# Cross attention scores in five passes for two chunks, with operand parts moved to the other half of the partitions

**Profile.** How to read it: one execution, slowest core, us unless ns; L and a number is a source line. 1 busy time by engine, 2 the same in 40 slices (tenths; PEclk the granted TensorE clock), 3 DMA queues, 4 the chain that set the end, 5 groups by cost and what they waited for, 6 DMA issues and landing times. The chain is left out here.

```text
span 2223.0 us, 41275 instructions; the slowest of 8 cores (2203.7 to 2223.0 us)
## 1 busy us (share of the span) xinstructions
PE 1830.7 (82%) x16390; PEld 1545.2 (70%) x16390; DVE 1263.7 (57%) x2592; ACT 1002.8 (45%) x1794; POOL 681.0 (31%) x585
## 2 busy tenths in 40 slices
PE   5999985997999979699999999999577545336787
PEld 4888873775889869588888888888456324325674
DVE  3555546764377756566776767767112399433551
ACT  2333323664778734366666666666122122012541
POOL 2191007883888732222122221221101022011200
PEclk9999996998999989699999999999656666556796
DMA  2000002320212000311222112220200200002100
GB/s 57 1 1 1 1 3 112 131 100 23 70 53 69 21 2 1 80 46 62 64 64 60 53 60 64 64 61 26 82 1 7 69 26 11 0 19 43 50 10 13
DMA packets 48914, 93.56 MB, mean 42 GB/s; under 512 B 13050, under 2 KB 31766, under 8 KB 48720
## 3 DMA queue, kind: packets, MB, share of 16 engines
q1 hardware_dynamic: 37066, 84.54, 12.2%
q10 hardware_dynamic: 11658, 6.39, 1.2%
HBM read 90.72 MB, written 0.20 MB: 41 GB/s over the span
## 5 line engine op out<-in xcount | busy, mean ns | idle before, releaser
L1987 ACT ACTIVATE x_sc<-x_sc 125x896 f32<-125x896 f32 x216 | 207.0, 958 | 246.2 <-DVE x_sc L2055 241.3
L1880 PE MATMUL ps<-x_tok,x_sc 125*64 125x97 f32 x6912 | 315.0, 250 | 0.0
L1880 PEld LDWEIGHTS ps<-x_tok,x_sc 125*64 125x64 f32 x6912 | 295.2, 138 | 17.7 <-issue 14.1
L2055 DVE TENSOR_TENSOR x_sc<-x_sc,ps 125x896 f32<-125x896 f32 x216 | 218.7, 1080 | 73.7 <-PE ps L1861 73.7
L1982 ACT COPY x_sc<-ps 125x448 f32<-125x448 f32 x432 | 201.8, 555 | 11.3 <-PE ps L1848 9.2
L1948 POOL TENSOR_TENSOR x_diag<-ident,x_negmax 112x448 fp32r<-112x448 f32 x36 | 33.6, 933 | 552.1 <-DVE x_negmax L2047 552.1
L1846 PE MATMUL ps<-x_q_high,x_k_high 96*125 96x448 f32 x432 | 171.1, 396 | 23.4 <-ACT x_sc L1982 20.7
L368 ACT ACTIVATE a_expo<-a_expo 112x448 f32<-112x448 f32 x112 | 64.7, 577 | 254.4 <-DVE a_expo L390 254.4
L2038 DVE TENSOR_TENSOR x_top<-x_top,x_sc 125x896 f32<-125x896 f32 x144 | 157.3, 1092 | 19.4 <-ACT x_sc L1982 4.8
L1363 POOL TENSOR_TENSOR f_h_low<-f_h,f_h_high 128x448 fp32r<-128x448 f32 x128 | 154.4, 1229 | 34.1 <-ACT f_h_high L1399 32.4
L208 POOL TENSOR_SCALAR stat<-moments 112x4 f32<-112x4 f32 (+1 forms) x42 | 9.6, 229 | 505.3 <-DVE moments L195 505.3
(11 more groups left out here) (486 smaller groups left out, 4102.9 us busy)
## 6 DMA issues: line engine op xcount, KB each, us to landing
x_tok<-in_ctx SPq DMA_DIRECT2D x36, 568.4 KB
x_kT<-in_ctxT SPq DMA_DIRECT2D x36, 562.5 KB
x_raw<-in_ctx SPq DMA_DIRECT2D x32, 568.4 KB
f_gates<-gate_rows SPq DMA_DIRECT2D x8, 896.0 KB
f_w<-in_L_ffn_ew SPq DMA_DIRECT2D x12, 256.0 KB
f_raw<-in_L_ffn_WfcT SPq DMA_DIRECT2D x10, 256.0 KB
f_raw<-in_L_ffn_WprojT SPq DMA_DIRECT2D x10, 256.0 KB
x_top_tok<-in_ctx SPq DMA_DIRECT2D x4, 568.4 KB
```

The lines of the kernel that those rows point to most:

```text
L1880: last = nc.tensor.matmul(mixed_of[SIDE * j:SIDE * j + SIDE, k, 0:DC + 1], sc[:, n % 2, c, at:at + SIDE], tok[:, n % CONTEXTS, c, :], star ...
L1987: nc.scalar.activation(part, part, ACT.Exp).then_inc(s["probs"], 1)
L2055: nc.vector.tensor_tensor(part, part, under(g.ps[0:LP, SHIFTS, 0:R], CE), ALU.add).then_inc(s["shifted"], 1)
```

**Timings so far.**

| | us or share |
|---|---|
| time, median of 3 runs | 2228.17 |
| profiled execution: time; span of its slowest core, which the profile shows | 2224.76; 2223.0 |
| TensorE matmuls busy over the span | 1830.7 (82%) |
| ScalarE busy over the span | 1002.8 (45%) |
| from 1300 to 1400 us (layer 1's cross attention): TensorE, VectorE, ScalarE busy | 97.82, 70.92, 65.49 |
| granted TensorE clock from 1300 to 1400 us | 1.00 |
| L1846, L1847, L1848, the three score matmuls, 432 each, busy | 171.1, 163.2, 163.7 |
| L1982, ScalarE copies of scores, 432, busy | 201.8 |

**Reference program.**

```python
q = (x @ Wq).reshape(B, S, HEADS, DIM_HEAD).transpose(0, 2, 1, 3)
k = (context @ Wk).reshape(B, L, HEADS, DIM_HEAD).transpose(0, 2, 1, 3)
v = (context @ Wv).reshape(B, L, HEADS, DIM_HEAD).transpose(0, 2, 1, 3)
attn = jnp.einsum('bhsd,bhld->bhsl', q, k) * scale      # 8 heads of 64
attn = jax.nn.softmax(attn, axis=-1)
out = jnp.einsum('bhsl,bhld->bhsd', attn, v)
return out.transpose(0, 2, 1, 3).reshape(B, S, INNER) @ Wo + bo
```

**Modification.** In each pair of chunks, the two matmuls of high keys by low queries contract 64 rows instead of 96: one reads partitions 0 to 63, the next 64 to 127, into two banks. For this SyncE copies, within SBUF, the first 64 rows of the odd chunks' high keys and of the low queries to partitions 64 to 127 of new tiles (`k_odd`, `q_odd`). The 32 rows that are left are copied to partitions 96 to 127 of the high keys and high queries, so that the matmul of high by high contracts 128 rows. The scores are issued by pairs: six matmul instructions as before, two with 64 rows, two with 128, two with 96. A pair waits for both of its banks.

```diff
@@ -1780,8 +1780,12 @@
     CE = LC // EXPS
     EARLY = 4
     HALF = H // 2
-    q_high, q_low = (sb(f"{name}_{n}", [DC, 2, TB, H, S], F32R) for n in ("q_high", "q_low"))
-    k_high, k_low = (sb(f"{name}_{n}", [DC, 2, LC, LP], F32R) for n in ("k_high", "k_low"))
+    FRONT, REST = slice(0, 64), slice(64, 128)
+    LATE, SPARE = slice(64, DC), slice(DC, 128)
+    q_high, q_odd = (sb(f"{name}_{n}", [128, 2, TB, H, S], F32R) for n in ("q_high", "q_odd"))
+    q_low = sb(f"{name}_q_low", [DC, 2, TB, H, S], F32R)
+    k_high, k_odd = sb(f"{name}_k_high", [128, 2, LC, LP], F32R), sb(f"{name}_k_odd", [128, 2, LC // 2, LP], F32R)
+    k_low = sb(f"{name}_k_low", [DC, 2, LC, LP], F32R)
     sc = sb(f"{name}_sc", [LP, 2, LC, R + SIDE - S])
     top = sb(f"{name}_top", [LP, 2, R])
     negmax, diag = sb(f"{name}_negmax", [RG, 2, G]), sb(f"{name}_diag", [RG, 2, G, RG], F32R)
@@ -1791,12 +1795,14 @@
     TURN_AT, SHIFT_AT = 4, 8
     more = lambda n: n < g.B
     queries_of = lambda a, n: a[:, n // TB % 2, n % TB, :, :].rearrange("p h t -> p (h t)")
+    bits = lambda a: a.bitcast(F32)
+    odd_of = lambda a: a.rearrange("p (c o) k -> p c o k", o=2)[:, :, 1, :]
     half_of = lambda a, m: a[:, m // 2 % 2, :, HALF * (m % 2):HALF * (m % 2) + HALF, :]
     made_queries = lambda: g.ps[0:DC, QUERIES, 0:HALF * TB * S].rearrange("p (h b t) -> p b h t", h=HALF, b=TB)
     mixed_of = g.ps[:, MIX, :].rearrange("p (k d) -> p k d", k=BLOCKS)
     turned_mix = g.ps[0:DC, LAST, :]
     with stage(nc, name, *[f"context_{u}" for u in range(CONTEXTS)], "keys_0", "keys_1", "set", "q", "q_high", "q_low",
-               "k_high", "k_low", "scores", "copied", "pair_max", "joined", "top_turned", "negmax", "diag",
+               "k_high", "k_low", "keys_spread_0", "keys_spread_1", "q_spread_0", "q_spread_1", "scores", "copied", "pair_max", "joined", "top_turned", "negmax", "diag",
                "minus_max", "shifted", "probs", "mixed", "inverse", "normal_o", "o_turned", "o_kept", "projected",
                "added") as (block, s):
         context = [s[f"context_{u}"] for u in range(CONTEXTS)]
@@ -1815,10 +1821,30 @@
                     sp.wait_ge(s["mixed"], n - CONTEXTS + 1)
                 sp.dma_start(tok[:, n % CONTEXTS, :, :], g.ctx[n, :, :, :]).then_inc(context[n % CONTEXTS], 16)
 
+            def spread_keys(n):
+                sp.wait_ge(s["k_high"], n + 1)
+                spread = s[f"keys_spread_{n % 2}"]
+                sp.dma_start(bits(k_high[SPARE, n % 2, :, :]), bits(k_high[LATE, n % 2, :, :])).then_inc(spread, 16)
+                sp.dma_start(bits(k_odd[REST, n % 2, :, :]), bits(odd_of(k_high[FRONT, n % 2, :, :]))).then_inc(spread, 16)
+
+            def spread_queries(m):
+                sp.wait_ge(s["q_low"], m + 1)
+                spread = s[f"q_spread_{m % 2}"]
+                sp.dma_start(bits(half_of(q_high[SPARE], m)), bits(half_of(q_low[LATE], m))).then_inc(spread, 16)
+                sp.dma_start(bits(half_of(q_odd[REST], m)), bits(half_of(q_low[FRONT], m))).then_inc(spread, 16)
+
             for n in range(1, CONTEXTS):
                 load_tokens(n)
+            spread_keys(0)
+            spread_queries(0)
+            spread_queries(1)
+            spread_keys(1)
+            spread_queries(2)
             for n in range(2, g.B):
                 load_keys(n)
+                spread_keys(n)
+                if more(n + 1):
+                    spread_queries(n + 1)
                 if more(n + 1) and not (n + 1 < CONTEXTS):
                     load_tokens(n + 1)
 
@@ -1834,19 +1860,25 @@
                                             g.tile_of(g.xnT, m // 2), start=True, stop=True)
                 last.then_inc(s["q"], 1)
 
-            def scores(n, c):
-                k = LC * n + c
-                if c == 0:
-
+            def scores(n, p):
+                k = LC * n + 2 * p + 1
+                if p == 0:
                     pe.wait_ge(s["q_low"], 2 * (n // TB) + 2)
                     pe.wait_ge(s["k_low"], n + 1)
+                    pe.wait_ge(s[f"keys_spread_{n % 2}"], 32 * (n // 2 + 1))
+                    pe.wait_ge(s["q_spread_0"], 32 * (n // TB + 1))
+                    pe.wait_ge(s["q_spread_1"], 32 * (n // TB + 1))
                 if not (k < RING):
                     pe.wait_ge(s["copied"], k - RING + 1)
-                out = g.ps[0:LP, c % RING, 0:R]
-                nc.tensor.matmul(out, k_high[:, n % 2, c, :], queries_of(q_high, n), start=True, stop=False)
-                nc.tensor.matmul(out, k_high[:, n % 2, c, :], queries_of(q_low, n), start=False, stop=False)
-                nc.tensor.matmul(out, k_low[:, n % 2, c, :], queries_of(q_high, n), start=False, stop=True)\
-                    .then_inc(s["scores"], 1)
+                out_of = lambda c: g.ps[0:LP, c % RING, 0:R]
+                nc.tensor.matmul(out_of(2 * p), k_high[FRONT, n % 2, 2 * p, :], queries_of(q_low[FRONT], n), start=True,
+                                 stop=False)
+                nc.tensor.matmul(out_of(2 * p + 1), k_odd[REST, n % 2, p, :], queries_of(q_odd[REST], n), start=True,
+                                 stop=False)
+                for c in (2 * p, 2 * p + 1):
+                    nc.tensor.matmul(out_of(c), k_high[:, n % 2, c, :], queries_of(q_high, n), start=False, stop=False)
+                    nc.tensor.matmul(out_of(c), k_low[:, n % 2, c, :], queries_of(q_high[0:DC], n), start=False, stop=True)\
+                        .then_inc(s["scores"], 1)
 
             def turn_top(n):
                 pe.wait_ge(s["joined"], n + 1)
@@ -1903,9 +1935,9 @@
                 last.then_inc(s["projected"], 1)
 
             def step(n):
-                for c in range(LC):
-                    if more(n + 1):
-                        scores(n + 1, c)
+                if more(n + 1):
+                    for p in range(PAIRS):
+                        scores(n + 1, p)
                 if n > 0:
                     turn_mix(n - 1)
                 if more(n + 3):
@@ -1922,8 +1954,8 @@
             pe.wait_ge(s["set"], 3)
             queries(0)
             queries(1)
-            for c in range(LC):
-                scores(0, c)
+            for p in range(PAIRS):
+                scores(0, p)
             queries(2)
             turn_top(0)
             minus_max(0)
@@ -1936,7 +1968,7 @@
         def _(pool):
             def low_keys(n):
                 pool.wait_ge(s["k_high"], n + 1)
-                nc.gpsimd.tensor_tensor(k_low[:, n % 2, :, :], kT[:, n % 2, :, :], k_high[:, n % 2, :, :],
+                nc.gpsimd.tensor_tensor(k_low[:, n % 2, :, :], kT[:, n % 2, :, :], k_high[0:DC, n % 2, :, :],
                                         ALU.subtract).then_inc(s["k_low"], 1)
 
             def diagonal(n):
@@ -1965,7 +1997,7 @@
         def _(act):
             def high_queries(m):
                 act.wait_ge(s["q"], m + 1)
-                nc.scalar.copy(half_of(q_high, m), made_queries()).then_inc(s["q_high"], 1)
+                nc.scalar.copy(half_of(q_high[0:DC], m), made_queries()).then_inc(s["q_high"], 1)
 
             def high_keys(n):
                 if n < 2:
@@ -1975,7 +2007,7 @@
                     act.wait_ge(s[f"keys_{n % 2}"], 16 * (n // 2))
                     act.wait_ge(s["scores"], LC * (n - 1))
                     act.wait_ge(s["k_low"], n - 1)
-                nc.scalar.copy(k_high[:, n % 2, :, :], kT[:, n % 2, :, :]).then_inc(s["k_high"], 1)
+                nc.scalar.copy(k_high[0:DC, n % 2, :, :], kT[:, n % 2, :, :]).then_inc(s["k_high"], 1)
 
             def keep_scores(n, c):
                 act.wait_ge(s["scores"], LC * n + c + 1)
@@ -2027,7 +2059,7 @@
         def _(dve):
             def low_queries(m):
                 dve.wait_ge(s["q_high"], m + 1)
-                nc.vector.tensor_tensor(half_of(q_low, m), made_queries(), half_of(q_high, m), ALU.subtract)\
+                nc.vector.tensor_tensor(half_of(q_low, m), made_queries(), half_of(q_high[0:DC], m), ALU.subtract)\
                     .then_inc(s["q_low"], 1)
 
             def pair_max(n, j):
```

**Outcome.** Slower: a run takes 3.8% more time than it did.

The change made the kernel slower: 2315.61 us median against 2230.71 us for the kernel before in the same comparison. The ratio is 1.0384, 95% interval 1.0354 to 1.0415, which is about 85 us. The profiled execution took 2313.93 us, with a span of 2312.1 us on its slowest core, core 0.

What follows compares the result with a forecast made beforehand. The prediction took TensorE as the bound where the change acts, busy 97.82 of 100 us. About 12 us saved less 6 us for later starts gave 6 to 7 us faster, 2221 us, range 2202 to 2238.

Steps and rivals of the forecast that it cites:

- The step that failed: Cross-attention scores: overlapping 64-row matmuls make a pair five starts, about 1.03 us instead of 1.24; 45 us over 36 sequences, partly expected.
- The strongest rival: Score pairs: no overlap, a pair still 1.24 us, scores end 0.2 us later per sequence, 2241 us; slower given 0.22.
- The ring of banks bounds the scores: Fourth pair waits for ScalarE's copy of chunk 3, limiting the gain to 0.35 us per sequence, about 12 us in all.
- Each start is later by 2.5 to 3 us for the copies: Start of each of two cross attentions: first scores wait for 172 KB of copies, 2.5 to 3 us, twice, 6 us.
- In the steady steps the copies have slack: Steady cross-attention steps: the copies within SBUF have over 4 us of slack.

**Why the prediction was wrong.**

The forecast was 2221 us in a range of 2202 to 2238, that is 6 to 7 us faster. The kernel took 2315.61 us, 3.8% (about 85 us) more than before. The main cause, the largest of three, is the price of going from 96- or 128-row matmuls to 64-row ones and back: 0.37 us for in and out together with the clock up, six times a sequence. Putting all matmuls back to 96 rows, with the copies and waits of the change kept, brought the ratio to before from 1.038 to 1.020, which is some 40 us. Making one matmul of three 64 rows in the kernel before, with nothing copied, cost 16%. Halving the number of these changes of form in the changed kernel took about 27 us off. The other two causes are a wait for two banks of the ring at once (about 24 us) and the late starts behind token loads (about 21 us).

**The step that failed: if the two 64-row matmuls of a pair of chunks overlap, the pair costs five starts, 1.03 us instead of 1.24.** The condition was met: they start at the same hundredth of a microsecond, both at 1302.76 us. The Trainium skill, "TensorE: Matmul & The Clock Gate", Part 3 (packing small matmuls), says that matmuls in different groups of rows run at the same time, starting a few nanoseconds apart; the trace agrees to its hundredth of a microsecond. The conclusion failed: a pair takes 1.40 us. The step priced the matmuls in their steady distance of 0.207 us, which holds only while the next weight load hides behind the running matmul. At each change of form it did not hide but started with its own matmul: the starts are 0.39, 0.31 and 0.29 us apart there. That lost 0.37 us a pair against the five starts, and turned a saving of 0.21 us into a loss of 0.16. The Trainium skill, "TensorEngine Tiling (Array Packing)", Key Properties, says that changing the tiling mode, not just the tile, drains TensorE; the trace agrees, with the gaps just named. The kernel before had no such change among its score matmuls, but its trace held signs of the price elsewhere, at the upper clock on core 1. In the self-attention a 112-row matmul starts 0.19 us after a 64-row one and 0.10 us after a 128-row one (62 and 38 cases), and a 64-row matmul starts 0.28 us after the 448-column matmul ahead of it where a 128-row one starts after 0.21. And in each step of the cross attention, where the mixing goes on with weights of 64 columns behind the 125 columns of the matmul that brings back the maxima, the weight load does not hide either: it starts with its matmul at 1313.07, 0.39 us after 1312.68. An estimate from these gaps, if a change of rows is taken to cost what the change of columns did: 0.07 for going in and 0.19 for coming out, 0.26 us a pair, more than the 0.21 saved. The first sequence of each cross attention paid as well: from its first score matmul to the matmul that brings back the maxima it took 19.6 us at a granted clock of 0.59, against 15.1 us at 0.81 before, and 14.8 at 0.82 with all matmuls at 96 rows.

**The strongest rival: they do not overlap, then 2241 us.** What came true was another case: they overlap, and a toll lies around them. Neither the rivals nor the range allowed for it.

**The ring of banks bounds the scores; its coarser wait costs 0.2 us a sequence.** The mechanism was right and its size too small. (The forecast put the start of the fourth pair 2.85 us after ScalarE's first copy. The rows before have chunk 3 copied 2.64 us after it, and in the changed kernel 2.71 was measured.) The pair-wise wait alone, put into the kernel before, gave steps of 20.14 us instead of 19.7 and 19.9 in turn. So the kind of step that the forecast had read, the one with an output projection, grew by 0.24 us, about as priced, and the kind in between by 0.44: there TensorE idled 1.2 us for the second bank where it had idled 0.8. In all the wait cost 1.1% (24 us). About half of that is not the wait but the clock: in five to eight of 31 steps, by core, the granted clock falls to its lower level for several microseconds; before it did so in the first step alone. The forecast had no term for the clock, and took the reading of 1.00 in the steady steps as given. That the idle stretch brings the fall is an inference: every fallen step past the first had one of 0.9 to 1.2 us, but two in three steps with such a stretch kept their clock, and with the lone 64-row matmuls the clock fell with no idle stretch at all. In the changed kernel, on core 1, such steps last 21.7 to 25.8 us instead of 20.5 or 21.0 and make up about 20 of the 51 us that layer 1's steps lost there.

**Each start is later by 2.5 to 3 us for the copies, 6 us in all.** The duration of a copy was right, 2.8 us in the median, but the start lost 10.5 us: 11.77 us of waiting instead of 1.27. The copies stand in line behind two token loads of 568 KB issued just before. With the copies ahead of the loads the wait was 4.38 us. At two starts this term was 21 us instead of 6. The difference between the two kernels that isolate it (copies and pair-wise waits, 1.020; pair-wise waits alone, 1.011) is 21 us too, with intervals that leave 5 to 38.

**In the steady steps the copies have slack.** That held as far as their time goes. With the copies running and with the copies absent the steps were both 20.14 us under the same waits.

Together: 24 us for the pair-wise wait with its clock, about 21 for the two starts, about 40 for the changes of form with theirs. These are differences between successive kernels, so their sum is the 85 by construction. The traces check them apart. The 31 steps of layer 1 took 614.2 us before (mean of the eight cores), 636.5 with the pair-wise wait alone, 636.5 with the copies too, and 663.9 with the 64-row matmuls as well; the last 27 us, 4 in layer 3's steps and 5 at each of the two first sequences make 41. In these steps the clock fell as often with the changes of form as without (41 and 42 of 240), but a step with a fall lost 3.4 us more instead of 2.2 against the same step with its clock up. What the clock alone is worth stays open; no run here held it fixed.

**What to carry to other kernels.**

Two matmuls that run at once in halves of the array saved nothing here when each couple stood alone (1.40 us a pair against 1.24), and next to nothing when two couples followed each other (2.43 us for four chunks against 2.48); longer rows of couples were not tried. Count the changes of form before counting the saved matmul, and take the price from the distances between starts at such a change. Before a wait is made coarser, look at what the engine behind it then does: with an idle stretch of about 1 us in a stage whose clock was 1.00, the falls of the clock here cost as much again as the wait. And a small copy issued behind large loads is late by their duration: 11.77 us of waiting here, 4.38 ahead of them.

**What the runs showed that was not expected.**

- Contracting 64 rows instead of 96 in one matmul of three made a chunk longer, from 0.62 to 0.99 us at the upper clock, and from 3 x 0.37 = 1.11 to 1.71 us at the lower.
- With one matmul of three at 64 rows in the kernel before, so twelve changes of form in and out a step, the granted clock averaged 0.73, 0.80 and 0.75 over the three windows of 100 us from 1200 to 1500 us though TensorE was shown busy 100.00 us in each; before it was 1.00 at 97.3, 97.8 and 97.1 us busy. This is more than half of the 16% that the lone 64-row matmul cost: steps of 30.2 us, of which 4.5 over the 19.8 are the gaps. Why the chip lowers the clock there was not tested.
- Going from 128 rows to 96 and back costs next to nothing: the starts are 0.20 to 0.21 us apart. A change to 64 rows is what costs.
